# A scan whose new state is summed by TensorE, three times as large, in the PSUM bank that tanh and the clip read

## The edit

The sum of stage 3 now holds three times the new q, with all its terms added by TensorE: the doubled coupling on the low parts of stage 2 and on the guess of stages 1 and 2 (c2_hi, c2_lo), three times the drive and p, twice the earlier cubic parts, the sum of two earlier points as a high and a low part (both_hi, both_lo), and a third cubic scan. tanh, the square and the clip of the next step read that bank. The high part of the next p is made from p_guess, in which guess41 stands in for the last point, and the low part takes the rest. The preparation of a chunk of the drive is cut into six instructions on ScalarE and VectorE that stand in different steps. The unit matrices and the doubled coupling lie in memory of the later mask. Declarations and some helpers are left out below; of the loops of ScalarE, VectorE and TensorE only the lines after the change are given, with a plus where they are new.

```diff
-LINEAR = [1.0 + HALF_H, HALF_H, HALF_H, 2.0 / 3.0 + DT / 3.0]
+LINEAR = 1.0 + HALF_H
+CUBE_LIMIT, NO_LIMIT = SIXTH_H * CLAMP * CLAMP, 3e38
...
 BACK = E2 * BETA
-UNITS = [SHORT_UNIT * times for times in [1.0, -1.0, 0.5, -HALF_H * E2, -DT * E2] + [1.0 - back for back in P_OF_P]]
+BACK_OF = [1.0 - P_OF_P[0], 1.0 - P_OF_P[1], 2.0 * (1.0 - P_OF_P[1]) + 1.0 - P_OF_P[2]]
+UNITS = [SHORT_UNIT * times for times in [1.0, -1.0, 0.5, 3.0, -3.0, -2.0, -HALF_H * E2, -DT * E2] + BACK_OF]
+PLUS, MINUS, HALF_OF, PLUS_THRICE, MINUS_THRICE, MINUS_TWICE, Q_ONCE, Q_TWICE, P_BACK1, P_BACK2, P_BACK3 = range(len(UNITS))
...
             pool.wait_ge(consts, 1)
             for i, times in enumerate(UNITS):
                 nc.gpsimd.tensor_scalar(diag[:, i, :], ident[:, :], times, None, ALU.mult).then_inc(diag_done, 1)
+            pool.wait_ge(c_split, 1)
+            for twice, once in ((c2_hi, c_hi), (c2_lo, c_lo)):
+                nc.gpsimd.tensor_scalar(twice, once[:, :, :], 2.0, None, ALU.mult).then_inc(c_twice, 1)
...
+            def guess_squared(i, of):
+                nc.scalar.activation(guess_square[:, i, :], of, ACT.Square, scale=by_cube).then_inc(guess_square_ready, 1)
+
+            def less_cube(i, now):
+                act.wait_ge(cube_hi_ready[i], now)
+                nc.scalar.activation(addend[:, i, :, 2], cube_hi[:, i, :], ACT.Copy, scale=-1.0)
...
+            def high_p(now, of):
+                nc.scalar.activation(p_hi[:, now % 2, :], of, ACT.Copy, scale=1.0 / SHORT_UNIT).then_inc(p_hi_ready, 1)
...
             for now in range(1, T + 1):
                 q1 = trace[:, now - 2, :] if now > 1 else q0[:, :]
+                chunk = now // FIRST + 1 if now // FIRST + 1 < DRIVE_CHUNKS else 0
                 piece = now - 1 - (T - SPLIT_STEPS)
 
+                if now > 1:
+                    act.wait_ge(coupled[3], now - 1)
+                else:
+                    act.wait_ge(q0_ready, 2)
+                tanh(0, state[3])
+                squared(0, state[3])
+                act.wait_ge(p_ready, now)
+                nc.scalar.activation(p_kept[:, :], p1[:, :], ACT.Copy, scale=NEXT_P)
                 if now > 1:
                     act.wait_ge(guess23_ready, now - 1)
                 guessed = guess23[:, :] if now > 1 else q0[:, :]
+                guess_squared(0, guessed)
                 if now > 1:
                     nc.scalar.activation(hi23[:, :], guessed, ACT.Tanh, scale=down).then_inc(hi23_ready, 1)
+                if now > 1:
+                    act.wait_ge(clip_ready, now - 1)
+                nc.scalar.activation(q_16[:, 0, :], q_thrice[:, :], ACT.Copy,
+                                     scale=1.0 / (3.0 * SHORT_UNIT)).then_inc(q_16_ready[0], 1)
+                less_cube(0, now)
+
+                act.wait_ge(act_ready, now)
                 tanh(1, q_act)
                 squared(1, q_act)
+                act.wait_ge(guess41_ready, now)
+                guess_squared(1, guess41[:, :])
+                nc.scalar.activation(hi41[:, :], guess41[:, :], ACT.Tanh, scale=down).then_inc(hi41_ready, 1)
+                if chunk and now % FIRST in (2, 3):
+                    act.wait_ge(xf_in, 16)
+                    driven(chunk, now % FIRST - 2)
+                elif chunk and now % FIRST in (4, 5):
+                    driven_high(chunk, now % FIRST - 4)
                 act.wait_ge(r2_ready, now)
                 short(1, r2_q[:, :])
 
                 act.wait_ge(coupled[1], now)
                 tanh(2, state[1])
                 squared(2, state[1])
+                less_cube(1, now)
+                act.wait_ge(q_both_ready, now)
+                nc.scalar.activation(both_hi[:, :], q_both[:, :], ACT.Copy, scale=1.0 / SHORT_UNIT).then_inc(both_hi_ready, 1)
                 act.wait_ge(r3_ready, now)
                 short(2, r3_q[:, :])
 
                 act.wait_ge(coupled[2], now)
                 tanh(3, state[2])
                 squared(3, state[2])
                 if piece >= 0:
                     if piece * SPLIT_COLS % PART_COLS == 0:
                         act.wait_ge(ffn_in[piece * SPLIT_COLS // PART_COLS], 16)
                     cols = slice(piece * SPLIT_COLS, (piece + 1) * SPLIT_COLS)
                     nc.scalar.activation(w_hi[:, cols], w_ffn[:, cols], ACT.Copy).then_inc(w_hi_done, 1)
                 if now < T:
+                    act.wait_ge(p_guess_ready, now)
+                    high_p(now + 1, p_guess[:, :])
...
+            def cube_high(i, of):
+                stt(out=cube_hi[:, i, :], in0=guess_square[:, i, :], scalar=HALF_H / SHORT_UNIT, in1=of, op0=ALU.subtract,
+                    op1=ALU.mult).then_inc(cube_hi_ready[i], 1)
...
                 low_p(now)
+                low_tanh(0, hi41, now)
+                dve.wait_ge(square_ready[0], now)
+                nc.vector.tensor_scalar(curve[:, :], square[:, :], (CUBE_LIMIT if now > 1 else NO_LIMIT) / 3.0,
+                                        LINEAR / 3.0, ALU.min, ALU.subtract).then_inc(curve_ready, 1)
                 if now > 1:
+                    clipped(q_thrice[:, :], state[3], LOW, q_high).then_inc(clip_ready, 1)
+                dve.wait_ge(guess_square_ready, 2 * now - 1)
+                cube_high(0, guess23[:, :] if now > 1 else q0[:, :])
+                if now > 1:
+                    dve.wait_ge(clip_ready, now - 1)
+                else:
+                    dve.wait_ge(curve_ready, 1)
+                nc.vector.tensor_tensor(poly[:, :], curve[:, :], q_thrice[:, :], ALU.mult).then_inc(poly_ready, 1)
+                if now > 1:
+                    nc.vector.tensor_scalar(trace[:, now - 2, :], q_thrice[:, :], 1.0 / 3.0, None,
+                                            ALU.mult).then_inc(trace_ready, 1)
+                dve.wait_ge(poly_ready, now)
+                dve.wait_ge(coupled[0], now)
+                nc.vector.tensor_tensor(q_act, state[0], poly[:, :], ALU.subtract).then_inc(act_ready, 1)
+                nc.vector.tensor_tensor(q2, state[0], poly[:, :], ALU.subtract).then_inc(q2_ready, 1)
+
+                dve.wait_ge(trace_ready, now)
+                dve.wait_ge(q_16_ready[0], now)
+                axpy(q_lo[:, :], q1, 1.0 / SHORT_UNIT, q_16[:, 0, :], ALU.subtract).then_inc(q_lo_ready, 1)
+                axpy(p_sum1[:, :], q1, NEXT_Q[0], p_kept[:, :])
+                dve.wait_ge(q2_ready, now)
+                low_tanh(1, hi23, now)
+                if now == 1:
+                    dve.wait_ge(factors_set, 2)
+                cube_low(1, factor1[:, :, :], now)
+                axpy(guess41[:, :], q2, 2.0, q1, ALU.subtract).then_inc(guess41_ready, 1)
+                axpy(r2_q[:, :], q1, -BACK, q2).then_inc(r2_ready, 1)
+                dve.wait_ge(guess_square_ready, 2 * now)
+                cube_high(1, guess41[:, :])
+                axpy(p_sum2[:, :], q2, NEXT_Q[1], p_sum1[:, :]).then_inc(booked[0], 1)
+                if chunk and now % FIRST in (5, 6):
+                    drive_low(chunk, now % FIRST - 5)
+
+                low_tanh(2, hi23, now)
+                cube_low(2, factor2, now)
+                axpy(q_both[:, :], state[1], 2.0, q2).then_inc(q_both_ready, 1)
+                dve.wait_ge(booked[0], now)
+                axpy(r3_q[:, :], r2_q[:, :], -BACK, state[1]).then_inc(r3_ready, 1)
                 if now < T:
                     if now % FIRST == 0:
                         dve.wait_ge(drive_done, 2 * (now // FIRST) + 2)
                     nc.vector.tensor_tensor(x_step[:, :], drive[:, now, :], drive[:, now - 1, :], ALU.subtract)
+                axpy(p_sum3[:, :], state[1], NEXT_Q[2], p_sum2[:, :]).then_inc(booked[1], 1)
                 if piece > 0:
                     dve.wait_ge(w_hi_done, piece)
                     cols = slice((piece - 1) * SPLIT_COLS, piece * SPLIT_COLS)
                     nc.vector.tensor_tensor(w_lo[:, cols], w_ffn[:, cols], w_hi[:, cols].bitcast(F32),
                                             ALU.subtract).then_inc(w_split, 1)
+                if now < T:
+                    dve.wait_ge(booked[1], now)
+                    nc.vector.tensor_tensor(back[:, :], x_step[:, :], q2, ALU.subtract)
+                    axpy(p_guess[:, :], guess41[:, :], NEXT_Q[3], p_sum3[:, :]).then_inc(p_guess_ready, 1)
+                dve.wait_ge(both_hi_ready, now)
+                axpy(both_lo[:, :], q_both[:, :], 1.0 / SHORT_UNIT, both_hi[:, :], ALU.subtract).then_inc(both_lo_ready, 1)
 
                 low_tanh(3, hi41, now)
+                cube_low(3, factor3, now)
                 if now < T:
+                    axpy(p_next[:, :], state[2], 2.0 * NEXT_Q[3], p_sum3[:, :]).then_inc(p_next_ready, 1)
+                    dve.wait_ge(p_next_ready, now)
+                    axpy(guess23[:, :], state[2], 4.0, back[:, :]).then_inc(guess23_ready, 1)
                     clipped(p1[:, :], p_next[:, :], P_LOW, p_high).then_inc(p_ready, 1)
+
+            dve.wait_ge(coupled[3], T)
```

(171 more changed lines are left out.)

98 lines of the change are left out of this document (14 added, 84 removed).

## The computation

```python
def _derivative(q, p, drive, coupling, bias):
    i_couple = jnp.tanh(q) @ coupling.T
    dq = q - q ** 3 / 3.0 - p + drive + i_couple + bias
    dp = EPSILON * (q + ALPHA - BETA * p)
    return (dq, dp)

def _rk4_step(q, p, drive, coupling, bias):
    dq1, dp1 = _derivative(q, p, drive, coupling, bias)
    dq2, dp2 = _derivative(q + 0.5 * DT * dq1, p + 0.5 * DT * dp1, drive, coupling, bias)
    dq3, dp3 = _derivative(q + 0.5 * DT * dq2, p + 0.5 * DT * dp2, drive, coupling, bias)
    dq4, dp4 = _derivative(q + DT * dq3, p + DT * dp3, drive, coupling, bias)
    q_next = q + DT / 6.0 * (dq1 + 2 * dq2 + 2 * dq3 + dq4)
    p_next = p + DT / 6.0 * (dp1 + 2 * dp2 + 2 * dp3 + dp4)
    q_next = jnp.clip(q_next, -CLAMP, CLAMP)
    p_next = jnp.clip(p_next, -CLAMP, CLAMP)
    return (q_next, p_next)
```

## Where the time went without the edit

| | before |
|---|---|
| median of 3 runs | 629.94 us (627.7 to 630.01) |
| the profiled execution's own time, its span | 631.14 us, 629.3 us |
| PE / DVE / ACT busy share of the span | 84% / 84% / 61% |
| chain that ended last: DVE / ACT / PE | 60% / 18% / 15% |
| first and last start of line 756 (once a step) | 11.2 us, 513.4 us |

### Its profile

One profiled execution on the slowest core, in us unless ns is written; L12 is line 12 of the kernel. 1 busy time (PEld: TensorE's weight loads), 2 busy tenths in 40 slices (PEclk: granted clock), 3 DMA queues, 4 the chain that ended last, 5 costly groups with the idle time before them and its releaser, 6 DMA issues.

```text
span 629.3 us, 28509 instructions
## 1 busy us (share of the span) xinstructions
PE 528.5 (84%) x10583; PEld 433.9 (69%) x10583; DVE 531.7 (84%) x4174; ACT 384.9 (61%) x2421; POOL 10.7 (2%) x33
## 2 busy tenths in 40 slices
PE   3788888888888888888887888888888888998997
PEld 2666666666666666666666666666666675887897
DVE  5888888888999898989998898999999986756576
ACT  3666666666666666666666666666666664346463
POOL 3000000000000000000000000000000002000000
PEclk9999999999999999999999999999999999989999
DMA  4000000000000111100000000000000000000002
GB/s 158 20 19 21 20 20 20 20 20 19 21 19 21 36 36 38 36 4 3 4 3 3 4 3 4 3 5 3 3 4 3 4 3 0 1 1 2 2 1 68
DMA packets 6507, 10.57 MB, mean 17 GB/s; under 512 B 1744, under 2 KB 3040, under 8 KB 6368
## 3 DMA queue, kind: packets, MB, share of 16 engines
q1 hardware_dynamic: 6368, 8.76, 4.6%
HBM read 7.70 MB, written 1.05 MB: 14 GB/s over the span
## 4 chain that ended last, share of the span: by engine, by line
DVE 60%; ACT 18%; PE 15%; issue 6%; DMA 0%; ACTq 0%; DVEq 0%
DVE cubes L705 9%; ACT q L471 9%; DVE th_lo L697 7%; ACT psum L464 6%; DVE poly L700 4%; DVE p L722 4%; DVE trace L722 4%; DVE guess L692 4%; DVE psum L756 4%; DVE psum L692 4%; DVE p_next L692 4%; DVE r_q L692 3%; DVE base L692 2%; ACT square L467 2%; DVE factor L757 2%
## 5 line engine op out<-in xcount | busy, mean ns | idle before, releaser
L1001 PE MATMUL psum<-hi,c_lo 128*128 128x8 f16 x2048 | 157.6, 171 | 16.0 <-DVE c_lo L685 2.6
L1001 PE MATMUL psum<-th_lo,c_hi 128*128 128x8 f16 x2048 | 139.0, 175 | 22.0 <-DVE th_lo L697 4.8
L1001 PE MATMUL psum<-hi,c_hi 128*128 128x8 f16 x2048 | 155.0, 169 | 0.0
L1005 PE MATMUL psum<-resid,diag 128*128 128x16 f16 x1024 | 107.0, 180 | 48.7 <-DVE p_lo L692 48.7
L1001 PEld LDWEIGHTS psum<-hi,c_lo 128*128 128x128 f16 x2048 | 124.5, 106 | 26.8 <-ACT hi L502 24.2
L1001 PEld LDWEIGHTS psum<-th_lo,c_hi 128*128 128x128 f16 x2048 | 94.9, 108 | 69.4 <-DVE th_lo L697 29.3
L697 DVE TENSOR_TENSOR th_lo<-psum,hi 128x16 f16<-128x16 f32 x512 | 88.5, 173 | 45.5 <-ACT psum L464 41.6
L1001 PEld LDWEIGHTS psum<-hi,c_hi 128*128 128x128 f16 x2048 | 121.5, 104 | 0.0
L471 ACT ACTIVATE q<-r_q 128x16 f16<-128x16 f32 x256 | 55.3, 216 | 97.4 <-DVE r_q L692 97.4
L1005 PE MATMUL psum<-p_hi,diag 128*128 128x16 f16 x896 | 111.4, 178 | 0.0
L1005 PEld LDWEIGHTS psum<-resid,diag 128*128 128x128 f16 x1024 | 66.9, 105 | 59.3 <-DVE p_lo L692 54.3
(11 more groups left out here) (200 smaller groups left out, 1356.8 us busy)
## 6 DMA issues: line engine op xcount, KB each, us to landing
w_ffn<-in_w_gate_up_t SPq DMA_DIRECT2D x8, 256.0 KB, 2.8
w_ffn<-in_w_down_t SPq DMA_DIRECT2D x4, 256.0 KB, 2.9
xt<-in_x_tok SPq DMA_DIRECT2D x4, 256.0 KB, 3.1
hm<-in_cond_row SPq DMA_DIRECT2D x4, 256.0 KB, 3.4
out_y<-xt SPq DMA_DIRECT2D x8, 128.0 KB, 1.8
qtok<-in_x_feat SPq DMA_DIRECT2D x1, 896.0 KB, 5.2
ct<-in_coupling_t SPq DMA_DIRECT2D x1, 256.0 KB, 2.7
wqt<-in_wq_t SPq DMA_DIRECT2D x1, 256.0 KB, 5.2
```

Of the source, the lines that this page charges most:

```text
L1001: return mm(state[s][:, m * B:(m + 1) * B], part[:, k, m * P:(m + 1) * P], moving[:, k * B:(k + 1) * B], start=start, stop=stop)
L1005: return mm(state[s], diag[:, which, :], moving, start=False, stop=stop)
```

## Forecast, written ahead of the run

Bound by a serial chain of tanh, low part and low products four times a step, VectorE's and ScalarE's queues close behind; -0.2 + 0.12 + 0.16 = about +0.08 us a step, +10 us, shaded to 637 us, range 614 to 650.

## Measured

New time over old: 1.0319, so slower.

The kernel became slower: 649.66 us (median of 4 runs, 648.13 to 650.57) against 629.97 us, a ratio of 1.0319 with a 95% interval of 1.03 to 1.0338. The profiled execution took 648.85 us, its span is 647.1 us.

The account below looks back on a forecast made before the run.

Parts of the forecast that it names:

- Stage 3: From low part to the next tanh, 0.87 us before: tanh reads PSUM directly, saving about 0.2 us a step.
- Stage 1: ScalarE takes the guess's square and tanh ahead of the short copy, both waiting for VectorE's guess: 0.12 us more.
- Stage 2: VectorE gets three more instructions and a wait on p_sum3 ahead of the fourth low part: 0.16 us more.
- Stage 0: Loses the early clip but must finish clip and polynomial in line before q_act: about even.
- keeping the whole 0.2 us: Other side: the three additions fall into idle time of the queues, about 606 us; chance of faster 0.32.
- Spread chunks and longer set-up about cancel: Preparing the drive's chunks in spread pieces and the longer set-up: about no net change in time.
- mostly fits into its waits: TensorE's added products mostly fit into its waits; no separate time given.

## Looking back

### Why the prediction had the direction right and the size too small

The forecast was slower by 7 us, 637 us with a range of 614 to 650; it became slower by 19.7 us, 649.66 us, which the range just holds, but the effect is almost three times the forecast.

- **Main cause.** The change put VectorE's and ScalarE's instructions in an order in which each step's chain waits behind work that is not yet needed. With the same instructions on every engine and only three groups of them moved, the kernel took 621.7 us, 1.7% less than the kernel before (ratio 0.9831, 0.9801 to 0.9861), where the change as made took 649.66 us, 3.2% more. So the added work does not explain the loss. In the kernel before, they stood elsewhere: the difference of two drives (x_step) behind the first low part of a step, the tanh of the guess behind the third tanh, and a polynomial filled the time between p_next (the next p before its clip) and that clip.
- **Stage 3, forecast to save about 0.2 us a step: right.** In the step of the traces that was compared, from the low part of the fourth tanh to the next tanh it took 0.87 us before and 0.61 us after, 0.26 us less. tanh reads the bank directly, and VectorE's step between them is gone.
- **Stage 1, forecast at +0.12 us: right, +0.10 us.** ScalarE makes the guess's square and tanh ahead of a short copy, and the third tanh stands behind all three. With the two moved behind that tanh, and the cubic's high part with them, the time fell by 10.4 us. Stage 1 won 0.12 us, but stage 2 lost 0.11 us of it. The starts of the steps in the two traces put a gain of 5.2 us into the plain step and of 7.2 us into the steps that prepare a chunk of the drive; in the traced execution the part behind the scan was 2 us longer, at a granted clock of 0.95 against 0.98.
- **Stage 2, forecast to hold the fourth low part 0.16 us longer: right.** From the third tanh to that low part it went from 1.04 to 1.19 us (302.04 to 303.23 in the timeline after), 0.15 us more. Moving only x_step to where VectorE idles gave 8.8 us back.
- **Stage 0: this step failed.** It was forecast to lose "the early clip" but to have to "finish clip and polynomial in line before q_act: about even". It took 0.12 us more in the step compared and 0.13 us by the median of all steps, about 16 us in the scan. The prediction weighed the early clip against the polynomial and left out p. The guess for the next step, which does not use p_next, stands behind the wait for it, so the clip of p and the low part of p come late, and the low part of tanh is next in the same queue: it started 0.33 us after its tanh (303.84 to 304.17), against 0.23 us before. The cubic of that stage, all of it behind that low part now, comes late with it. Letting the guess run ahead of that wait brought the low part to 0.24 us behind its tanh, the stage from 1.17 to 1.09 us by the median (1.04 us before the change), and the time to 637.7 us. That one line is worth 12 us. The rest of the loss of this stage, 0.05 us, no run took away.
- **The sum, and luck in the direction.** The forecast terms for stages 3, 1 and 2 were -0.2, +0.12 and +0.16, +0.08 us a step or 10 us, shaded to 7 us. (The rows behind the first give -0.23, with which the sum would be +0.05 us and 6 us; and keeping the whole 0.2 us would lead to 604 us, not to the 606 us that the prediction names.) Measured, the three come to -0.26 + 0.10 + 0.15 = -0.01 us. So the reasons given for a slower kernel would have left the step as it was; what made it slower is stage 0, which was put at nothing. With it the step compared is 0.11 us longer, the median step 0.131 us, 16.6 us over 127 steps.
- **"Spread chunks and longer set-up about cancel": missed.** The steps with a chunk's instructions cost 1.8 us more and the start 0.8 us, so both add, 2.6 us. With the square and the tanh of the guess behind the third tanh, the same steps stood only 1.0 us above the median, not 8.2 us: so most of what a chunk costs hangs on the order on ScalarE, where its instructions stood between the tanh of the guess and the short copy.
- **TensorE "mostly fits into its waits": right as far as it was tested.** Without 13 of the 22 matmuls a step that the change adds, the kernel took 647.29 us, 2.4 us less, which is not clear of noise.

What stays open: whether, once the order is mended, the additional matmuls or VectorE's own 32 instructions a step bind; no run took either away there. Nor did a run put the instructions of the kernel before into another order, so how much of the 28 us it could win too is not known.

### What to carry to other kernels

When a change moves work off one engine, write down the new queue of each in-order engine for one step, with the time at which each input arrives, and ask of every instruction whether the next one on the chain stands behind it. An instruction that depends on nothing recent belongs in front of a wait, not behind it, and here it paid to hold a loop between two engines (guess, its square, the cubic from it) out of the queue ahead of the critical instruction. Check every stage in this way, those that the change seems to leave even too.

### What the runs showed of the hardware

In these traces a VectorE instruction on a 128 x 16 tile that does not wait for its predecessor mostly starts 0.07 to 0.09 us behind it, although each runs 0.15 to 0.17 us. Behind a wait for the result of the instruction just before (p_next), the guess started 0.19 us after it, and without that wait 0.07 us. So a needless wait on the same engine cost about 0.12 us. The Trainium skill, in "VectorE: DVE Perf Modes", section "Rules for kernel authors", advises for chained operations to "Minimize op *count*, not sems". For these small tiles the runs do not agree: with 4313 VectorE instructions in each kernel, the place of one wait made 12 us of difference (649.66 against 637.7 us), and three changes of order together 28 us (621.7 us).
